# Seven batches of unread identity products in TensorE's queue of a four-layer graph network

## The chip, the cores and the metric

The kernel runs on the eight cores of one Trainium2 chip, four on each of its two dies. Each core does the same program on 16 graphs of its own, without talking to the others. The metric is the device time of the slowest core, in microseconds. The kernel before took 355.74 us, the median of three runs (354.12 to 357.97).

## The reference

128 graphs of 128 nodes with 256 features pass four layers, each added to its input: an attention network with two stages and two linear maps (layer 0), a four-head graph attention (1), a four-head dot-product attention with projections (2), and an attention with a bilinear score (3). What TensorE's last jobs compute is layer 3:

```python
h = jnp.maximum(_layernorm(x, axis=-1), 0.0)
h1 = jnp.einsum('bnc,cd->bnd', inp, W1)
h2 = jnp.einsum('bnc,cd->bnd', inp, W2)
h3 = jnp.einsum('bnc,cd->bnd', inp, W3)
e = jnp.einsum('bnd,bmd->bnm', h1, h2)
e = jax.nn.leaky_relu(e, ALPHA)
e = jnp.where(adj[None, :, :] > 0, e, NEG_INF)
attention = jax.nn.softmax(e, axis=-1)
h_prime = jnp.einsum('bnm,bmd->bnd', attention, h3)
return jax.nn.relu(h_prime)
```

Its first jobs are the start of layer 0, the same normalisation followed by `relu(x @ mlp1_w + mlp1_b)` and by `h = out @ W_fc`, whose attention scores need `h @ a`.

## The kernel before

A core holds 16 graphs as 8 units of 2 graphs (u = 0 to 7). All four layers of a unit are cut into jobs of TensorE, each of which fills one of the eight banks of accumulation memory and is emptied by VectorE or ScalarE. The jobs of all units are woven into one order per engine, written out by hand at the end of each engine's block. `BANK_JOBS` lists for each bank the jobs that use it, one after another. An engine runs its list in order; a semaphore wait stops everything behind it on that engine.

A job function on TensorE first waits for its data (for instance `S["axn_ready"]`, VectorE's normalised rows), then calls `claim`, which waits until the bank's last job has been taken out and returns the bank, and then issues its matmuls. A wait goes onto the next instruction issued. float32r products are split in three (helper `three`, L407, L408, L409: high by high, high by low, low by high). Transposes are products with the identity `ident` (helper `transposes`, L418). A plain float32 product is two records in the trace, a transpose one.

The jobs that matter here:
- `warm` (L481): twelve products of the identity with itself into bank 7 at the very start, before any data is there.
- `xt(u)`: four transposes of the normalised input, after VectorE's `a_normalise` (L1024). ScalarE and then VectorE (`xt_lo`, L1040) take them out and split them in high and low.
- `m1(u, j)`: the first projection, 12 matmuls for each j, 24 for a unit. It waits for `xt` to be taken.
- `h1(u, g)`: the second projection, 12 long matmuls for each of the two graphs.
- `s1(u)` (L504): one float32 product of `ones` with the diagonals of scores, after VectorE's `diag` (L1072).
- `p(u, 0)`: two transposes of the normalised attention, L418.
- `x_c(u)`, `g_c(u)`, `h_c(u)`, `s_c(u)`, `p_c(u)`, `y_c(u)`: layer 3, with the bank jobs 3x, 3g, 3h, 3s, 3p and 3y. 3x is transposes, 3g and 3h projections, 3s the scores (L667, L671). Then ScalarE and VectorE do the softmax and GpSimd its last product (L1346), 3p transposes it (taken out by ScalarE, L904), 3y is the last product (L684). VectorE adds it to x (L1220) and the queue of SyncE stores.

TensorE begins with warm(0, 0); warm(0, 1); xt(0); m1(0, 0); m1(0, 1); xt(1); m1(1, 0); m1(1, 1); h1(0, 0); h1(0, 1); xt(2); fold(0, 0); xt(3); s1(0); h1(1, 0); h1(1, 1); p(0, 0), and ends with x_c(7); g_c(7); h_c(7); s_c(7); p_c(7); y_c(7).

Of the kernel before, what the change touches and what calls it, by code (L numbers as in the profile page):

```python
# [98 lines left out]
ROW_PAIRS = (  # L99
    "brow:0:0 brow:2:0 brow:4:0 brow:6:0",  # L100
    "brow:1:0 brow:3:0 brow:5:0 brow:7:0",
)


def gnn_stack_kernel(nc, ins, out):
# [3 lines left out]
    UNITS, N, _ = ins["x"].shape  # L109
    HID = ins["a_fc"].shape[0] // 2  # L110
    HEADS = 4
    P = 128
# [10 lines left out]
    with ctx:  # L123
        def sb(name, shape, dt=f32):
            return ctx.enter_context(nc.sbuf_tensor(name, shape, dt))
# [18 lines left out]
        ident = sb("ident", [P, P])  # L144
# [28 lines left out]
        def flat(tile):  # L173
            return tile[:, :, :].rearrange("p a b -> p (a b)")
# [7 lines left out]
        for table in (PAGE_TILES, ROW_PAIRS):  # L182
            for i, tiles in enumerate(table):
                previous = None
                for text in tiles.split():
                    name, u, k = text.split(":")
# [3 lines left out]
        def tile(name, u, k=0):  # L190
            return (pages_r if name in F32R_TILES else pages)[page_of[name, u, k]][:, :]
# [74 lines left out]
        bank_of, before = {}, {}  # L266
        for i, jobs in enumerate(BANK_JOBS):
            previous = None
            for text in jobs.split():
                name, u, k = text.split(":")  # L270
# [4 lines left out]
        def at(u, n, k):  # L275

            return u * n + k + 1
# [4 lines left out]
        def taken(name, u, k=0):  # L282
            return J[name].taken, at(u, J[name].n, k)
# [45 lines left out]
        w_loaded = [(sem(f"w_part{i}_loaded"), 16) for i in range(HC + FC)]  # L329
        w_loaded += [(sem("w_mlp2_hand_loaded"), 16 * 3)] * 3 + [(sem("w_l1_loaded"), 16)] + [(sem("w_late_loaded"), 16 * 5)] * 5  # L330
        SPLIT = {(name, c): i + 1 for i, (name, _, cs) in enumerate(w_parts) for c in range(cs.start, cs.stop)}

        f_plan = [("w_l1T", staged(tile("f", 0, 0)), None, l1_a, fah_w, FC, FC, 2 * HEADS),
# [10 lines left out]
        with nc.Block() as block:  # L344
            @block.sync
            def _(sp):
                def load_x(u):
                    sp.dma_start(flat(x[u]), ins["x"][u]).then_inc(x_loaded[u], 16)

                def load_weight(name):  # L350
                    for i, (n, w, cs) in enumerate(w_parts):
                        if n == name:
                            step = w[0].shape[2]
                            sp.dma_start(tile("w", i), ins[name][:, cs.start * step:cs.stop * step]).then_inc(w_loaded[i][0], 16)

                def load_fold(j):
                    left, st, right, right_st, w, kc, dc, n, loaded = f_plan[j]
                    if right:
                        sp.dma_start(right_st, ins[right]).then_inc(loaded, 16)
                    for s, part in enumerate(st):  # L360
                        sp.dma_start(part, ins[left][:, s * W:(s + 1) * W]).then_inc(loaded, 16)

                load_x(0)
                load_weight("w_mlp1")
                sp.dma_start(vectors[:, :], ins["vectors"]).then_inc(vectors_loaded, 16)
                load_x(1)
                load_weight("w_fc")
                sp.dma_start(flat(fc_a), ins["a_fc"].rearrange("(a n) -> a n", a=1).to_broadcast([P, 2 * HID])).then_inc(fc_a_loaded, 16)
                load_x(2)
                load_weight("w_mlp2")  # L370
                sp.dma_start(adj_i, ins["adj"]).then_inc(adj_loaded, 16)
                load_weight("w_hand")
                load_x(3)
                sp.dma_start(flat(rows), ins["rows"].rearrange("(a n) -> a n", a=1).to_broadcast([P, 4 * F])).then_inc(rows_loaded, 16)
                load_fold(0)
                load_weight("w_l1")
                load_x(4)
                for name in ("w_q", "w_k", "w_v", "w_o", "w_h3"):
                    load_weight(name)
                load_fold(1)  # L380
                for u in range(5, UNITS):
                    load_x(u)
                for u in range(UNITS):
                    sp.wait_ge(*taken("3y", u))
                    sp.dma_start(out[u], flat(x[u])).then_inc(out_stored, 16)
                sp.wait_ge(out_stored, 16 * UNITS)

            @block.tensor
            def _(pe):
                def claim(name, u, k=0):  # L390

                    job = before[name, u, k]
                    if job:
                        pe.wait_ge(*taken(*job))
                    return bank_of[name, u, k]

                def need_split(u, name, c):
# [66 lines left out]
                def fold(u, j):  # L464
                    left, st, right, right_st, w, kc, dc, n, loaded = f_plan[j]
                    psum = claim("fold", 0, j)
                    if not right:
                        pe.wait_ge(vectors_loaded, 16)
                    pe.wait_ge(loaded, 16 * (len(st) + (1 if right else 0)))
                    for k in range(kc):  # L470
                        for d in range(dc):
                            last = nc.tensor.matmul(psum[:, k * n:(k + 1) * n], stage_rows(st, d, dc)[:, k * P:(k + 1) * P],
                                                    cols(right_st, dc)[:, d, :], start=d == 0, stop=d == dc - 1)
                    last.then_inc(J["fold"].full, 1)
# [9 lines left out]
                def xt(u):  # L484
                    pe.wait_ge(S["axn_ready"], at(u, 1, 0))
                    if u == 0:
                        pe.wait_ge(ident_ready, 2)
                    psum = claim("xt", u)
                    transposes(psum, [cols(tile("axn", u), G)[:, g, c * P:(c + 1) * P] for c in range(FC) for g in range(G)]).then_inc(J["xt"].full, 1)

                def m1(u, j):
                    pe.wait_ge(*taken("xt", u))
                    psum = claim("m1", u, j)
                    project(psum, mlp1_w, halves("ain", u), FC, (2 * j, 2 * j + 1), (u, "w_mlp1")).then_inc(J["m1"].full, 1)
# [220 lines left out]
            def _(act):  # L715
                def weight_hi(u, i):
                    _, w, cs = w_parts[i]
                    act.wait_ge(*w_loaded[i])
                    nc.scalar.activation(w[0][:, cs, :], cols(tile("w", i), cs.stop - cs.start), ACT.Copy).then_inc(w_hi_ready, 1)
# [228 lines left out]
            def _(dve):  # L948
# [8 lines left out]
                def weight_lo(u, i):  # L957
                    _, w, cs = w_parts[i]
                    dve.wait_ge(w_hi_ready, i + 1)
                    nc.vector.tensor_tensor(w[1][:, cs, :], cols(tile("w", i), cs.stop - cs.start), w[0][:, cs, :], ALU.subtract).then_inc(w_split, 1)  # L960
# [446 lines left out]
```

## Time and profile before

| | us |
|---|---|
| median of the timed runs | 355.74 |
| profiled execution, its own time | 358.04 |
| its span, core 3, the slowest | 356.3 |
| shortest span, core 6 | 351.1 |
| TensorE matmul busy, core 3 | 331.6 (93%) |
| VectorE busy | 285.7 (80%) |
| ScalarE busy | 262.6 (74%) |
| GpSimd busy | 116.2 (33%) |

The span runs from the first to the last instruction of a core. A busy time is the time in which an engine has an instruction under way; a matmul's end is modelled, and back-to-back matmuls overlap in their records, so their spacing is told by their starts. The granted clock is the share of TensorE's full 2.4 GHz that it was given; it has two levels here, 1.0 and 0.5. Where no level is on record yet, at the very start, the profile prints 1.00, although the lengths of the records tell otherwise.

### The profile page before, as it was taken

The numbers are of one execution on the slowest core, as the hardware profiler recorded it, in microseconds if no ns is written. First come the engines' busy times: TensorE is split into PE (matmuls) and PEld (weight loads), VectorE is DVE, ScalarE is ACT, GpSimd is POOL, SyncE is SP. The second block draws the span as 40 slices with busy tenths as digits, with TensorE's granted clock in tenths as the row PEclk, the third lists the DMA queues.
The fourth block names the chain that finished last, engine by engine and source line by source line (L and its number), as shares of the span: only waits on it lengthen the run. The fifth ranks groups of instructions, "written<-read, shape, count | busy, mean of one in ns | idle before, by whom it ended". The sixth has DMA issues, their size and how long they took to land. (4 is left out here: it accounts for less than half of the span.)

```text
span 356.3 us, 7616 instructions; the slowest of 8 cores (351.1 to 356.3 us)
## 1 busy us (share of the span) xinstructions
PE 331.6 (93%) x2520; PEld 300.3 (84%) x2520; DVE 285.7 (80%) x779; ACT 262.6 (74%) x776; POOL 116.2 (33%) x154
## 2 busy tenths in 40 slices
PE   5698999999999999998999799999989999999973
PEld 5586998999798899997998699889988988989961
DVE  6578899999999669998899969997894976682531
ACT  3554985889985899698943998699579789565531
POOL 2120021132206052633434251424453382362220
PEclk9878999999999999999999999999999999999996
DMA  7994000000000000000000000000000000200010
GB/s 139 345 271 140 1 2 0 3 2 1 0 3 1 2 3 0 3 3 0 0 2 3 1 2 0 3 3 0 2 0 4 2 0 2 89 3 31 29 61 29
DMA packets 5510, 10.53 MB, mean 30 GB/s; under 512 B 736, under 2 KB 864, under 8 KB 5472
## 3 DMA queue, kind: packets, MB, share of 16 engines
q1 hardware_dynamic: 5472, 10.04, 9.2%
q8 instruction: 21, 0.34, 0.4%
q14 instruction: 17, 0.14, 0.1%
HBM read 7.94 MB, written 2.10 MB: 28 GB/s over the span
## 5 line engine op out<-in xcount | busy, mean ns | idle before, releaser
L418 PE MATMUL bank<-ident,page 128*128 128x128 f32 x336 | 47.5, 277 | 8.7 <-DVE page L1024 4.6
L1316 POOL TENSOR_TENSOR page<-page,stat 128x512 f32<-128x512 f32 x32 | 35.8, 1121 | 53.1 <-DVE stat L1161 30.1
L418 PEld LDWEIGHTS bank<-ident,page 128*128 128x128 f32 x336 | 37.5, 141 | 14.0 <-DVE page L1024 7.0
L407 PE MATMUL bank<-page_f32r,mlp_w_hi 128*128 128x256 f32 x128 | 39.9, 312 | 3.0 <-DVE page_f32r L1040 2.8
L408 PE MATMUL bank<-page_f32r,mlp_w_hi 128*128 128x256 f32 x128 | 37.2, 290 | 0.0
L409 PE MATMUL bank<-page_f32r,mlp_w_lo 128*128 128x256 f32 x128 | 37.2, 290 | 0.0
L1291 POOL TENSOR_TENSOR stat<-stat,eps_t 128x2 f32<-128x2 f32 x32 | 8.3, 259 | 88.4 <-DVE stat L1019 88.4
L1306 POOL TENSOR_TENSOR page<-page,stat 128x256 f32<-128x256 f32 x16 | 10.8, 672 | 61.5 <-DVE stat L1081 61.4
L1024 DVE TENSOR_SCALAR page<-x,stat 128x256 f32<-128x256 f32 x64 | 28.2, 482 | 1.9 <-POOL stat L1293 1.6
L407 PEld LDWEIGHTS bank<-page_f32r,mlp_w_hi 128*128 128x128 f32 x128 | 25.4, 199 | 4.4 <-DVE page_f32r L1040 3.3
L407 PE MATMUL bank<-fc_w_hi,page_f32r 128*128 128x512 f32 x64 | 26.9, 420 | 0.0
L839 ACT ACTIVATE page<-bank,stat 128x128 f32<-128x128 f32 x64 | 22.6, 381 | 5.2 <-DVE stat L1156 5.2
L408 PE MATMUL bank<-fc_w_lo,page_f32r 128*128 128x512 f32 x64 | 25.8, 403 | 0.0
L408 PEld LDWEIGHTS bank<-page_f32r,mlp_w_hi 128*128 128x128 f32 x128 | 25.5, 199 | 0.3
L409 PE MATMUL bank<-fc_w_hi,page_f32r 128*128 128x512 f32 x64 | 25.7, 401 | 0.0
L409 PEld LDWEIGHTS bank<-page_f32r,mlp_w_lo 128*128 128x128 f32 x128 | 25.5, 199 | 0.0
L839 ACT ACTIVATE page<-page,stat 128x128 f32<-128x128 f32 x64 | 24.9, 408 | 0.0
L1293 POOL TENSOR_TENSOR stat<-stat,pow_t 128x2 f32<-128x2 f32 x32 | 23.7, 742 | 2.5
L1015 DVE BATCH_NORM_STATS2 stat<-x 128x6 f32<-128x256 f32 x64 | 23.7, 412 | 0.5 <-DMA x<-in_x 0.4
L1065 DVE SCALAR_TENSOR_TENSOR page<-page,fc_a 128x512 f32<-128x512 f32 x32 | 22.4, 736 | 1.3 <-ACT page L744 1.2
L847 ACT ACTIVATE page<-bank 128x512 f32<-128x512 f32 x32 | 17.8, 605 | 3.8 <-PE bank L418 3.7
L744 ACT ACTIVATE page<-bank 128x512 f32<-128x512 f32 x16 | 9.4, 599 | 12.1 <-PE bank L409 12.0
(210 smaller groups left out, 1154.1 us busy)
## 6 DMA issues: line engine op xcount, KB each, us to landing
x<-in_x SPq DMA_DIRECT2D x8, 256.0 KB, 9.9
out<-x SPq DMA_DIRECT2D x8, 256.0 KB, 2.0
page<-in_w_mlp SPq DMA_DIRECT2D x4, 256.0 KB, 6.1
page<-in_w_fc SPq DMA_DIRECT2D x4, 256.0 KB, 9.0
fc_a<-in_a_fc SPq DMA_DIRECT2D x1, 512.0 KB, 9.8
rows<-in_rows SPq DMA_DIRECT2D x1, 512.0 KB, 11.4
page<-in_w_hand SPq DMA_DIRECT2D x1, 256.0 KB, 8.9
page<-in_w_l1T SPq DMA_DIRECT2D x1, 256.0 KB, 11.8
```

The costliest lines, as they stand in the source:

```text
L407: nc.tensor.matmul(psum, lhs[0], rhs[0], start=start, stop=False)
L408: nc.tensor.matmul(psum, lhs[0], rhs[1], start=False, stop=False)
L409: return nc.tensor.matmul(psum, lhs[1], rhs[0], start=False, stop=stop)
L418: last = nc.tensor.transpose(psum[:, i * P:(i + 1) * P], s, ident[:, :])
L839: last = nc.scalar.activation(z[:, h * N:(h + 1) * N], src[:, h * N:(h + 1) * N], ACT.Exp, bias=row_max(u)[:, g * HEADS + h:g * HEADS + h ...
L847: nc.scalar.activation(tile(f"bpt{l}", u, g), bank(f"{l}p", u, g)[:, :], ACT.Copy).then_inc(J[f"{l}p"].taken, 1)
L1015: last = nc.vector.bn_stats(st[:, g, :], src[:, g, :])
L1024: last = nc.vector.tensor_scalar(xn[:, g, :], src[:, g, :], mv[:, g, 0:1], rs[:, g:g + 1], ALU.subtract, ALU.mult)
L1065: last = nc.vector.scalar_tensor_tensor(out=unused[:, 0:a.shape[2]], in0=h, scalar=1.0, in1=a[:, k, :], op0=ALU.mult, op1=ALU.mult, accum_ ...
L1293: return nc.gpsimd.tensor_tensor(rs, ve, pow_t[:, :], ALU.pow)
L1306: nc.gpsimd.tensor_tensor(z, z, spread(row_inv(u)[:, 0:G]), ALU.mult).then_inc(S[f"a{which + 1}_norm"], 1)
L1316: nc.gpsimd.tensor_tensor(z, z, spread(row_inv(u)[:, g * HEADS:(g + 1) * HEADS]), ALU.mult).then_inc(S[f"b{l}_norm"], 1)
```

## The change

`claim` gets a table of seven jobs and a number for each. When one of them claims its bank, it now does that many products of the identity with itself, 128 by 128 in float32, into the first 128 columns of that bank, behind the wait for the bank. Nobody reads them: the job's own first product starts the bank anew. They are 5 ahead of m1(0, 0), 7 ahead of xt(1), 5 ahead of m1(1, 0), 7 ahead of s1(0), 5 ahead of 3g(7), 10 ahead of 3p(7) and 2 ahead of 3y(7): 41 in all.

```diff
+IDLE_PRODUCTS = (
+    "xt:1:0:7 m1:1:0:5 m1:0:0:5 s1:0:0:7 3g:7:0:5 3p:7:0:10 3y:7:0:2"
+)
...
             def _(pe):
+                idle_products = {}
+                for text in IDLE_PRODUCTS.split():
+                    name, u, k, n = text.split(":")
+                    idle_products[name, int(u), int(k)] = int(n)
+
                 def claim(name, u, k=0):
 
                     job = before[name, u, k]
                     if job:
                         pe.wait_ge(*taken(*job))
+                    for _ in range(idle_products.get((name, u, k), 0)):
+                        nc.tensor.matmul(bank_of[name, u, k][:, 0:P], ident[:, :], ident[:, :], start=True, stop=True)
                     return bank_of[name, u, k]
```

All lines below it move down by 12; L406 is the new product, L418 becomes L430, L407 to L409 become L419 to L421, L684 becomes L696.

On TensorE, at xt(1) and the start of m1(1, 0), the kernel before has these rows (s_axn_ready is VectorE's normalised input, jxt_taken the emptied transposes):

```order
L418 MATMUL bank<-ident,page 128x128 [waits s_axn_ready]
L418 MATMUL bank<-ident,page 128x128 x3
L407 MATMUL bank<-page_f32r,mlp_w_hi 128x256 [waits jxt_taken]
L408 MATMUL bank<-page_f32r,mlp_w_hi 128x256
L409 MATMUL bank<-page_f32r,mlp_w_lo 128x256
```

and with the change:

```order
L406 MATMUL bank<-ident 128x128 [waits s_axn_ready]
L406 MATMUL bank<-ident 128x128 x6
L430 MATMUL bank<-ident,page 128x128 x4
L406 MATMUL bank<-ident 128x128 [waits jxt_taken]
L406 MATMUL bank<-ident 128x128 x4
L419 MATMUL bank<-page_f32r,mlp_w_hi 128x256
L420 MATMUL bank<-page_f32r,mlp_w_hi 128x256
L421 MATMUL bank<-page_f32r,mlp_w_lo 128x256
```

The waits have moved from the job's first matmul to the first idle product; the job's own work stands behind all of them.

At the end of TensorE's list, from s_c(7) on, the kernel before has (s_c_norm is GpSimd's last product of the softmax, j3p_taken ScalarE's copy of its transposes):

```order
L667 MATMUL bank<-mask_gt,ident_bf 128x256 [waits j2y_taken,s_c_whole,j3g_taken]
L671 MATMUL bank<-page 128x128 x4
L418 MATMUL bank<-ident,page 128x128 [waits j3h_taken,s_c_norm]
L418 MATMUL bank<-ident,page 128x128
L684 MATMUL bank<-page 128x256 [waits j3p_taken,j3h_taken]
L684 MATMUL bank<-page 128x256
```

and with the change:

```order
L679 MATMUL bank<-mask_gt,ident_bf 128x256 [waits j2y_taken,s_c_whole,j3g_taken]
L683 MATMUL bank<-page 128x128 x4
L406 MATMUL bank<-ident 128x128 [waits j3h_taken,s_c_norm]
L406 MATMUL bank<-ident 128x128 x9
L430 MATMUL bank<-ident,page 128x128 x2
L406 MATMUL bank<-ident 128x128 [waits j3p_taken,j3h_taken]
L406 MATMUL bank<-ident 128x128
L696 MATMUL bank<-page 128x256 x2
```

Here too the products stand between the wait and the job's own matmuls. The other engines' lists are the same as before.

## Rows read from the trace of the kernel before

**Rows 1.** List of cores: span and mean granted clock of TensorE.

```profile
core 0: 352.6 us, clock 0.990
...
core 2: 354.0 us, clock 0.980
core 3: 356.3 us, clock 0.976
...
core 6: 351.1 us, clock 0.990
```

**Rows 2.** Stretches, core 3: length, busy of PE, PEld, DVE, ACT, POOL, clock, DMA.

```profile
9.00:18.00 9.00, 5.56 (x38) 5.12 (x37) 5.32 (x13) 5.27 (x11) 0.89 (x2) 0.83 1.01 346
...
27.00:36.00 9.00, 7.34 (x34) 5.76 (x33) 7.41 (x25) 3.99 (x11) 1.11 (x3) 0.81 0.40 130
...
200.00:250.00 50.00, 47.73 (x407) 44.17 (x406) 44.12 (x118) 44.35 (x134) 19.79 (x24) 1.00 0.01 1
...
347.00:356.30 9.30, 2.85 (x7) 1.46 (x6) 1.28 (x3) 1.65 (x6) 0.61 (x1) 0.63 0.07 28
```

**Rows 3.** Timeline, core 3, TensorE: start, length, what, idle before and its releaser.

```profile
1.85 4.30 PE L481 MATMUL bank<-ident 128*128 128x128 f32 x24 [1.85 <-POOL pow_t L1285]
...
13.81 0.66 PE L418 MATMUL bank<-ident,page 128*128 128x128 f32 x4 [2.03 <-DVE page L1024]
15.88 0.58 PE L407 MATMUL bank<-page_f32r,mlp_w_hi 128*128 128x256 f32 x1 [1.41 <-DVE page_f32r L1040]
...
26.93 0.60 PE L418 MATMUL bank<-ident,page 128*128 128x128 f32 x4
...
30.47 0.70 PE L504 MATMUL bank<-page,ones 128*128 128x256 f32 x2 [1.66 <-DVE page L1072]
...
38.28 0.38 PE L418 MATMUL bank<-ident,page 128*128 128x128 f32 x2
```

**Rows 4.** The same on core 6: m1(1), xt(2), s1(0), p(0, 0).

```profile
15.92 0.39 PE L407 MATMUL bank<-page_f32r,mlp_w_hi 128*128 128x256 f32 x1 [1.71 <-DVE page_f32r L1040]
...
24.37 0.60 PE L418 MATMUL bank<-ident,page 128*128 128x128 f32 x4
...
27.91 0.70 PE L504 MATMUL bank<-page,ones 128*128 128x256 f32 x2 [1.66 <-DVE page L1072]
...
34.10 0.38 PE L418 MATMUL bank<-ident,page 128*128 128x128 f32 x2
```

**Rows 5.** The same on core 2: m1(0) at its start, xt(1), p(0, 0).

```profile
9.69 0.58 PE L407 MATMUL bank<-page_f32r,mlp_w_hi 128*128 128x256 f32 x1 [1.60 <-DVE page_f32r L1040]
...
14.98 1.04 PE L418 MATMUL bank<-ident,page 128*128 128x128 f32 x4
...
37.08 0.38 PE L418 MATMUL bank<-ident,page 128*128 128x128 f32 x2
```

**Rows 6.** Line L481, core 3, in 1.8:4.7 and 4.75:6.2: ns min/median/max, first and last start.

```profile
L481 PE MATMUL bank<-ident x13: 357/421/582, 1.9 to 4.6; 128*128 128x128 f32 x13
...
L481 PE MATMUL bank<-ident x13: 274/275/421, 4.4 to 5.9; 128*128 128x128 f32 x13
```

**Rows 7.** Timeline, core 3, the end: TensorE and VectorE's last addition.

```profile
339.96 1.13 PE L684 MATMUL bank<-page 128*128 128x256 f32 x4 [0.47 <-ACT page L904]
...
342.94 0.39 PE L407 MATMUL bank<-page_f32r,bil_w_hi 128*128 128x256 f32 x1 [1.41 <-DVE page_f32r L1207]
...
346.03 1.06 PE L671 MATMUL bank<-page 128*128 128x128 f32 x8
...
349.82 0.69 PE L418 MATMUL bank<-ident,page 128*128 128x128 f32 x2 [2.73 <-POOL page L1346]
...
350.98 2.07 PE L684 MATMUL bank<-page 128*128 128x256 f32 x4 [0.47 <-ACT page L904]
...
353.09 0.69 DVE L1220 SCALAR_TENSOR_TENSOR x<-bank,x 128x512 f32<-128x512 f32 x1 [4.02 <-PE bank L684]
```

**Rows 8.** The same on core 6: 3p(7) and 3y(7).

```profile
345.61 0.44 PE L418 MATMUL bank<-ident,page 128*128 128x128 f32 x2 [2.73 <-POOL page L1346]
346.52 1.39 PE L684 MATMUL bank<-page 128*128 128x256 f32 x4 [0.47 <-ACT page L904]
```

## The prediction

> **What bounds the kernel now.** I read the list of cores first. The time is that of the slowest of eight cores, and they run the same program on equal work, yet core 6 needs 351.1 us and core 3 needs 356.3, with mean granted clocks of 0.990 and 0.976 [rows 1]. So I looked for where TensorE's clock is granted at half. The stretches of core 3 show 0.83 at 9 to 18 us, 0.81 at 27 to 36 and 0.63 in the last nine, and full clock in the stretch of the middle that is shown, where TensorE works 47.73 of 50 us [rows 2]. The middle is bound by TensorE and runs alike on every core; the cores differ by what the clock does at the two ends.
>
> TensorE's own order of time then gives two marks. p(0, 0), the first pair of transposes of an attention, starts at 38.28 us on core 3, 34.10 on core 6 and 37.08 on core 2 [rows 3 to 5]. From there to the end of the span it is 356.3 - 38.28 = 318.0, 351.1 - 34.10 = 317.0 and 354.0 - 37.08 = 316.9 us [rows 1]. A front that is 4.2 us later ends 4.2 us later, and a last micro-second more where the last product runs at half clock. So I price the change as a delay of p(0, 0) plus what is added behind 3g(7).
>
> **What one idle product costs.** The trace has them already: the twelve at L481 are 24 records, two for a product [rows 3]. At half clock 13 records start between 1.9 and 4.6 us, 0.22 apart; once the clock is up a record is 275 ns long instead of 421 [rows 6]. At full clock the nearest rows are the four products of the same size at L671: eight records in 1.06 us, each 0.28 long by its like at L481, so starts 0.11 apart [rows 6, 7]. A product thus holds TensorE 0.22 us at full clock and 0.44 at half. All 41 are 9.0 us at full clock.
>
> **Where they stand.** The rows of order decide the sign. The product carries the wait (s_axn_ready, jxt_taken, s_c_norm), and the job's own work stands behind it. TensorE therefore still idles through the wait, then does the products, and only then what others wait for. Nothing is filled except what a later job had to wait for anyway. Place by place, for core 3:
> - m1(0, 0), 5 products, 1.1 us. The projection ends 1.1 later, but xt(1) waits 2.03 us for VectorE, whose normalising does not depend on m1 [rows 3]. Cost 0 here. Core 2 has no idle there (24 half-clock records run from 9.69 into the transposes at 14.98 [rows 5]), so it pays 1.1 us, or 2.2 at half clock.
> - xt(1), 7 products, 1.54 us, and m1(1, 0), 5 products, 1.1 us. Both sit between VectorE's signal and TensorE's answer, and m1(1) is behind both: +2.64. Against it, core 3 ran m1(1) at half clock after the idle 2.03 and 1.41 us: 15.88 to 26.93 is 11.05 us, where core 6 took 15.92 to 24.37, 8.45 [rows 3, 4]. With TensorE busy 1.1 us longer ahead of xt(1) and 1.54 inside the gap, I expect this stretch at full clock: -2.60. Net 0.
> - s1(0), 7 products, 1.54 us, behind a wait of 1.66 us for the diagonal. The dense h1(1) follows in either kernel, so the products fill no idle; they only put more work where the clock is already low. From s1(0) to p(0, 0) is 7.81 us on core 3 and 6.19 on core 6, which kept its clock [rows 3, 4]. The idle that precedes is untouched, so I leave that 1.62 as it is: +1.54.
>
> For core 3 the front costs about 1.5 us: p(0, 0) at 39.8. Core 2 lost its clock before m1(0), gains nothing back, and gets 1.1 + 2.64 + 1.54 = 5.3: p(0, 0) at 42.4, or 43.5 with the first five at half clock. The slowest core sets the time. I take 41.2, near the middle of 39.8 and 42.4, since such an early fall need not meet a core in each run: +2.9 on the slowest.
> - 3g(7), 5 products at full clock: +1.1. The g and h projections and s(7) follow without a pause.
> - 3p(7), 10 products, after 2.73 us of idle [rows 7]: 2.2 us at full clock, 4.4 at half. On core 3 the transposes behind that wait are already slow (0.69 us against 0.44 on core 6), so there it is 4.4; on core 6 the clock fell during the last products, 1.39 us against 2.07 at half and 1.13 at full [rows 7, 8], so with about a quarter of their work left: near 347.3, 1.7 us after the wait's end at 345.61. With such a fall eight products pass at full clock and two at half: 1.76 + 0.88 = 2.6.
> - 3y(7), 2 products, after 0.47 us: 0.44 or 0.88; I take 0.88, half clock by then. The last two products themselves stay at 2.07 as on core 3.
>
> Nothing covers these: behind them stand only VectorE's last addition, 353.09 us, and the store. Tail: 1.1 + 2.6 + 0.9 = +4.6, between 2.5 (all at full clock: 1.1 + 2.2 + 0.44, less 1.2 regained: transposes 0.69 to 0.44, last products 2.07 to 1.13) and 6.4 (1.1 + 4.4 + 0.88).
>
> **The sum.** 2.9 + 4.6 = +7.5 us. The profiled execution took 358.04 us, 1.7 more than its span, so it would take 365.5; but it lies above the three timed runs (354.12 to 357.97), which I read as the same kernel with kinder clocks, so the shift goes on their median: 355.74 + 7.5 = 363.2. VectorE, ScalarE, GpSimd and the queues have the same instructions in the same order, each later by what it waits for.
>
> **A rule of the skill.** The Trainium skill, "TensorE: Matmul & The Clock Gate", section "Why this matters for your kernels", says that idle gaps between bursts of matmuls make the clock fall back, so that bursts should follow closely. The trace agrees in that core 3's fall comes after the idle at 11.8 to 15.9 us. By that rule, if these products closed the gaps, the change would end as the third rival below. The same page, section "Step-by-step: what each phase is for", says that only weight loads are pulled ahead and matmuls stay in program order, which speaks against it: products behind a wait cannot run in it.
>
> **The rivals.**
> 1. *Nothing is regained and the tail meets half clock at once.* For it: all three half-clock stretches follow idle that the products do not shorten. Core 2's front, 42.4 to 43.5 against 38.28, is +4.1 to +5.2; the tail is +6.4. Time 366 to 367.3.
> 2. *The front is absorbed in the middle.* TensorE idles 2.27 of 50 us in the stretch at 200 us [rows 2], for others' results. If those came no later, a later front would shrink there. Against: 4.2 us of front went through undiminished from core 6 to core 3. Only the tail is left: 355.74 + 4.6 = 360.3.
> 3. *Not slower by more than 1%: the clock holds.* One mechanism: TensorE's longer bursts keep the clock up wherever core 3 lost it. The front is 0 + 1.54 - 1.62, about 0, and the tail 2.5: 358.2, +0.7%. It decides when about 4.4 of the 5.4 us that half clock costs core 3 (2.60 + 1.62 + 1.2) are regained, on every core, as one core is enough to lose. Against: the idle ahead of s1(0) and of 3p(7) remains whole.
> 4. *Faster.* Even rival 3 ends above today's time. It needs rivals 2 and 3 together and more, for instance a better start on all cores.
>
> **Chances.** My forecast 0.56 (its own range 359.8 to 367: front +1.6 to +5.2, tail +2.5 to +6.4), rival 1 0.18, rival 2 0.09, rival 3 0.13, rival 4 0.04. The range 358.8 to 367.3 leaves out rivals 3 and 4 and some of the upper end. About 1% is what a measurement of this kernel can tell from no change; so faster by over 1% has 0.04, within 1% 0.13, slower 0.83.
>
> **What would show it.** In the changed profile the idle ahead of xt(1), m1(1, 0), s1(0), 3g(7), 3p(7) and 3y(7) should be as long as now (1.41 and 2.73 us where no other queue is involved), with the products behind it and not in it; 2 records each, 0.11 or 0.22 us apart. The idle ahead of xt(1) may shrink by up to 1.1 us through m1(0, 0). m1(1) should run at 0.12 us a record. p(0, 0) should start at 39.8 or later on all cores, and from p(0, 0) to 3g(7) nothing should change. From the end of L671 of s(7) to the last addition there should be 3 to 5 us more. I am wrong if the clock stays up from p(7) to the end on all cores, or if the time from p(0, 0) to 3g(7) shrinks.

## The result, and the profile after

The changed kernel takes 364.19 us (median; 362.9 to 365.1 over four runs) against 356.86 for the kernel before (354.12 to 358.2 over four runs, three of them those behind the 355.74 above): 1.021 times as long, 95% interval 1.014 to 1.029. A later run of it, on another occasion, gives 1.0247 (1.0233 to 1.0261). The forecast of 363.2 lies 1 us below, inside its range; the shift was forecast at +7.5 us and is +7.3 in the first comparison and +8.7 in the later one. The +7.3 rests on only four runs of the kernel before. Its medians in the experiments below, over 9 to 28 runs, are 355.48 to 355.79, against which 364.19 is 8.4 to 8.7 us more: the change costs about one micro-second more than was forecast.

| | before | after |
|---|---|---|
| median of the runs, us | 356.86 | 364.19 |
| profiled execution, its own time | 358.04 | 362.9 |
| its span (slowest core) | 356.3 (core 3) | 361.1 (core 5) |
| shortest span | 351.1 | 358.7 |
| TensorE matmul records | 2520 | 2602 |
| TensorE busy | 331.6 | 338.1 |
| GpSimd, ScalarE, VectorE busy | 116.2, 262.6, 285.7 | 117.8, 262.6, 285.6 |

The profiled executions are not typical of either side: before, it was among the slowest of its kernel, after, the fastest. Their difference of 4.9 us is smaller than that of the medians. The list of cores of the changed kernel:

```profile
core 0: 358.9 us, clock 1.000
core 1: 358.7 us, clock 1.000
core 2: 360.3 us, clock 0.995
...
core 5: 361.1 us, clock 0.989
```

To be read beside [rows 1]: the mean clocks of the eight cores lay between 0.976 and 0.991 and now lie between 0.989 and 1.000. The cores have drawn together, from 5.2 us apart to 2.4, and all of them are later than any core was before. So the products did hold the clock, and cost more than that gave.

The costliest groups of instructions in the changed kernel's profile show where. The columns are busy time and mean length, then the idle time just ahead of the group and what ended most of it:

```profile
L406 PE MATMUL bank<-ident 128*128 128x128 f32 x82 | 13.5, 325 | 9.1 <-DVE page_f32r L1052 2.8
```

82 records are the 41 products. Ahead of them TensorE was idle for 9.1 us. None of this idle time was filled: the products start when it is over. The timeline of TensorE on core 5, in the columns of [rows 3]:

```profile
9.30 1.38 PE L406 MATMUL bank<-ident 128*128 128x128 f32 x10 [1.41 <-DVE page_f32r L1052]
...
13.54 1.83 PE L406 MATMUL bank<-ident 128*128 128x128 f32 x14
15.21 0.60 PE L430 MATMUL bank<-ident,page 128*128 128x128 f32 x4
17.22 1.38 PE L406 MATMUL bank<-ident 128*128 128x128 f32 x10 [1.41 <-DVE page_f32r L1052]
...
26.79 0.60 PE L430 MATMUL bank<-ident,page 128*128 128x128 f32 x4
...
30.32 1.83 PE L406 MATMUL bank<-ident 128*128 128x128 f32 x14 [1.66 <-DVE page L1084]
31.99 0.60 PE L516 MATMUL bank<-page,ones 128*128 128x256 f32 x2
...
37.92 0.38 PE L430 MATMUL bank<-ident,page 128*128 128x128 f32 x2
```

The idle times of 1.41 and 1.66 us stand unchanged beside those of [rows 3], and behind each now come the products: 1.67 us at xt(1) (13.54 to 15.21) and as much at s1(0) (30.32 to 31.99), at full clock, 0.24 us each. The idle ahead of xt(1), 2.03 us on core 3 before, is gone here. The five products of m1(0, 0) have taken 1.14 us of it; the rest is no work of theirs: m1(0, 0) starts 0.64 us later on this core (9.30 against 8.66), and VectorE begins to normalise the next unit 0.27 us earlier (12.76 against 13.03). From s1(0) to p(0, 0) it is 5.93 us; [rows 3] had 7.81 and [rows 4] 6.19.

The end of the same core, in the columns of [rows 7]:

```profile
342.50 1.38 PE L406 MATMUL bank<-ident 128*128 128x128 f32 x10 [1.41 <-DVE page_f32r L1219]
...
350.49 4.64 PE L406 MATMUL bank<-ident 128*128 128x128 f32 x20 [2.73 <-POOL page L1358]
354.92 0.64 PE L430 MATMUL bank<-ident,page 128*128 128x128 f32 x2
356.03 1.01 PE L406 MATMUL bank<-ident 128*128 128x128 f32 x4 [0.47 <-ACT page L916]
356.88 1.03 PE L696 MATMUL bank<-page 128*128 128x256 f32 x4
357.95 0.69 DVE L1232 SCALAR_TENSOR_TENSOR x<-bank,x 128x512 f32<-128x512 f32 x1 [8.20 <-PE bank L696]
```

and of core 0, whose clock never fell there:

```profile
350.88 2.50 PE L406 MATMUL bank<-ident 128*128 128x128 f32 x20 [2.73 <-POOL page L1358]
353.22 0.38 PE L430 MATMUL bank<-ident,page 128*128 128x128 f32 x2
...
354.62 1.03 PE L696 MATMUL bank<-page 128*128 128x256 f32 x4
```

The ten products of 3p(7) hold TensorE for 4.43 us on core 5, at half clock, and 2.34 on core 0, at full. The last product then takes 1.03 us on both, as on all eight cores, where it took 2.07 in [rows 7]. On core 5 the transposes behind the ten are still slow (0.64 us); on core 3 the clock comes back within the ten, and they are fast:

```profile
350.21 3.99 PE L406 MATMUL bank<-ident 128*128 128x128 f32 x20 [2.73 <-POOL page L1358]
354.04 0.38 PE L430 MATMUL bank<-ident,page 128*128 128x128 f32 x2
```

Between the marks, core 3 before against core 5 after: p(0, 0) starts at 38.28 and 37.92 us, so between these two cores the front shows no cost. From there to the first instruction of 3g(7) it is 304.66 and 304.58 us, the same. From 3g(7) to the last addition it is 10.15 and 15.45 us, +5.3. The front's cost does not show in this pair, only in the many runs below.

### The profile page after: what moved, and what is told of

Read it like the earlier page. It is cut to its first block and busy times, and to the rows that moved or that the text cites. A ratio compares the mean times of both kernels' runs of the same rounds, so it can differ in the third digit from the quotient of the medians.

```text
span 361.1 us, 7779 instructions; the slowest of 8 cores (358.7 to 361.1 us)
## 1 busy us (share of the span) xinstructions
PE 338.1 (94%) x2602; PEld 308.1 (85%) x2602; DVE 285.6 (79%) x779; ACT 262.6 (73%) x776; POOL 117.8 (33%) x154
## 5 line engine op out<-in xcount | busy, mean ns | idle before, releaser
L430 PE MATMUL bank<-ident,page 128*128 128x128 f32 x336 | 47.3, 277 | 4.3 <-DVE page L1036 3.0
L430 PEld LDWEIGHTS bank<-ident,page 128*128 128x128 f32 x336 | 37.7, 141 | 9.2 <-DVE page L1036 5.1
L419 PE MATMUL bank<-page_f32r,mlp_w_hi 128*128 128x256 f32 x128 | 38.8, 303 | 0.2 <-DVE page_f32r L1117 0.2
L420 PE MATMUL bank<-page_f32r,mlp_w_hi 128*128 128x256 f32 x128 | 36.1, 282 | 0.0
L421 PE MATMUL bank<-page_f32r,mlp_w_lo 128*128 128x256 f32 x128 | 36.1, 282 | 0.0
L419 PE MATMUL bank<-fc_w_hi,page_f32r 128*128 128x512 f32 x64 | 26.2, 409 | 0.0
L1305 POOL TENSOR_TENSOR stat<-stat,pow_t 128x2 f32<-128x2 f32 x32 | 24.9, 778 | 2.5
L419 PEld LDWEIGHTS bank<-page_f32r,mlp_w_hi 128*128 128x128 f32 x128 | 24.4, 190 | 1.1 <-DVE page_f32r L1117 0.6
L421 PE MATMUL bank<-fc_w_hi,page_f32r 128*128 128x512 f32 x64 | 25.1, 391 | 0.0
L420 PE MATMUL bank<-fc_w_lo,page_f32r 128*128 128x512 f32 x64 | 25.0, 390 | 0.0
L420 PEld LDWEIGHTS bank<-page_f32r,mlp_w_hi 128*128 128x128 f32 x128 | 24.4, 191 | 0.3
L421 PEld LDWEIGHTS bank<-page_f32r,mlp_w_lo 128*128 128x128 f32 x128 | 24.4, 190 | 0.0
L406 PE MATMUL bank<-ident 128*128 128x128 f32 x82 | 13.5, 325 | 9.1 <-DVE page_f32r L1052 2.8
L406 PEld LDWEIGHTS bank<-ident 128*128 128x128 f32 x82 | 12.0, 230 | 10.8 <-DVE page_f32r L1052 3.3
```

The lines of the kernel that those rows point to most:

```text
L406: nc.tensor.matmul(bank_of[name, u, k][:, 0:P], ident[:, :], ident[:, :], start=True, stop=True)
L419: nc.tensor.matmul(psum, lhs[0], rhs[0], start=start, stop=False)
L420: nc.tensor.matmul(psum, lhs[0], rhs[1], start=False, stop=False)
L421: return nc.tensor.matmul(psum, lhs[1], rhs[0], start=False, stop=stop)
L430: last = nc.tensor.transpose(psum[:, i * P:(i + 1) * P], s, ident[:, :])
L1305: return nc.gpsimd.tensor_tensor(rs, ve, pow_t[:, :], ALU.pow)
```

## The experiments

All use three marks: p(0, 0), the time from s1(0) to p(0, 0), and the last product L684 (L696 with the change). "Half-clock time" below is worked out from the runs' mean clocks, 2 x (1 - clock) x span, averaged over cores; the kernel before has 8.4 us of it, the changed kernel 3.9. It tells how long the clock was low, not what was lost: it includes time at the end in which TensorE has little or nothing left to do (core 2 with the front alone, 350 to 356 us: clock 0.50, TensorE busy 2.07 us). Ratios are to the kernel before on the same chip.

### The front alone, and the tail alone

```diff
-    "xt:1:0:7 m1:1:0:5 m1:0:0:5 s1:0:0:7 3g:7:0:5 3p:7:0:10 3y:7:0:2"
+    "xt:1:0:7 m1:1:0:5 m1:0:0:5 s1:0:0:7"
```

> Only the four places at the front (24 products), the tail as before. Theory A (the products cost their own length behind the wait, and what clock they save at m1(1) and h1(1) pays part of it back): p(0, 0) on the slowest core at 38.3 to 40 us as in the changed kernel (37.6 to 39.7), time about 1.5 to 3 us over the kernel before. Rival B (the front is free, its cost was paid by the clock entirely, and all of the loss is the tail's): no difference to the kernel before within 1 us.

Measured: 358.9 us against 355.79, 1.008 (1.005 to 1.011), +3.1. p(0, 0) starts at 37.7 to 39.4 us. This is theory A, at the upper edge of its time. What the profile pair had hidden shows in the spread: all eight cores are at 355.7 to 357.1, where cores of the kernel before reach 351. Half-clock time is 7.2 us, most of it at the end. On core 2 the tail reads:

```profile
349.31 0.69 PE L430 MATMUL bank<-ident,page 128*128 128x128 f32 x2 [2.73 <-POOL page L1358]
350.47 2.07 PE L696 MATMUL bank<-page 128*128 128x256 f32 x4 [0.47 <-ACT page L916]
```

Seven of the eight cores have a last product of 2.07 or 2.08 us in this profile, against two of eight in the profile before.

```diff
-    "xt:1:0:7 m1:1:0:5 m1:0:0:5 s1:0:0:7 3g:7:0:5 3p:7:0:10 3y:7:0:2"
+    "3g:7:0:5 3p:7:0:10 3y:7:0:2"
```

> Only the three places at the end (17 products), the front as before. Theory A: 4 to 5 us over the kernel before: 1.1 at 3g(7), 2.3 to 4.4 at 3p(7), 0.5 to 0.9 at 3y(7), less up to 1.2 for a faster last product. Rival B (the tail holds all of the loss): about 7 us over it.

Measured: 360.92 us, 1.0125 (1.009 to 1.016), +5.1: just above theory A's 4 to 5, and well under the rival's 7. The two halves add up, 3.1 + 5.1 = 8.2 against 8.7 for all seven in the later run. Core 3 shows how the price of the ten depends on where the clock falls, here in their midst:

```profile
348.88 3.54 PE L406 MATMUL bank<-ident 128*128 128x128 f32 x20 [2.73 <-POOL page L1358]
352.22 0.63 PE L430 MATMUL bank<-ident,page 128*128 128x128 f32 x2
```

With the front as it was, 5 of 8 cores again took 7.55 to 7.8 us from s1(0) to p(0, 0).

### 3p(7) alone

```diff
-    "xt:1:0:7 m1:1:0:5 m1:0:0:5 s1:0:0:7 3g:7:0:5 3p:7:0:10 3y:7:0:2"
+    "3p:7:0:10"
```

> Only the ten products ahead of 3p(7), behind its wait. Theory A: 2.3 us at full clock or up to 4.4 where the clock falls, less up to 1.0 for a last product at full clock (1.03 instead of 2.07): 2.5 to 3.5 us over the kernel before, so that 3g(7) and 3y(7) account for the other 1.6 of the tail's 5.1. Rival: the fall stays to the end as before and the cost is 4.4 or more.

Measured: 358.3 us against 355.74, +2.6; the ratio of 1.006 (1.003 to 1.009) puts it at 1.2 to 3.0 us. This is theory A's figure, at its lower edge. The traces give the split of the tail where no core's clock falls. From the first instruction of 3g(7) to the last addition it is 8.97 us before (core 4), 11.24 here (core 1) and 12.80 with all seventeen products (core 0 of the changed kernel): 2.3 us for the ten, and 1.6 for the seven at 3g(7) and 3y(7). Six of the eight cores had the clock up through the ten. On the other two the ten took 3.84 and 4.43 us. Core 7 is the one core here whose last product is still partly slow:

```profile
345.23 4.64 PE L406 MATMUL bank<-ident 128*128 128x128 f32 x20 [2.73 <-POOL page L1358]
349.66 0.63 PE L430 MATMUL bank<-ident,page 128*128 128x128 f32 x2
350.77 1.39 PE L696 MATMUL bank<-page 128*128 128x256 f32 x4 [0.47 <-ACT page L916]
```

### The five products of m1(0, 0)

```diff
-    "xt:1:0:7 m1:1:0:5 m1:0:0:5 s1:0:0:7 3g:7:0:5 3p:7:0:10 3y:7:0:2"
+    "xt:1:0:7 m1:1:0:5 s1:0:0:7 3g:7:0:5 3p:7:0:10 3y:7:0:2"
```

> The changed kernel without the five products ahead of m1(0, 0), the other six batches as they are. Theory A of the prediction (those five run in time that xt(1) waits for anyway): the same as all seven. Rival (they push xt(1) on most cores, since the idle ahead of it is short, and double where the clock falls early): 1 to 2 us under all seven.

> The changed kernel unaltered, to stand beside the run without the five products at m1(0, 0) on the same chip: about 364 us, 8.3 over the kernel before, the sum of the front alone (+3.1) and the tail alone (+5.1).

Measured on one chip, beside a kernel before of 355.48 us: 363.77 without the five (1.0235, interval 1.021 to 1.026), 364.19 with them (1.0247, 1.023 to 1.026), near the 364 expected. The difference of 0.4 us is within what these runs can tell apart, so the five cost little or nothing, as the first theory has it; a cost of up to about one micro-second is not excluded.

### Who keeps the clock up at h1(1)

In the profile before, 7 of 8 cores took 7.4 to 7.8 us from s1(0) to p(0, 0), in the one after none (5.9 all). The forecast had left this loss in place, so it had to be looked into.

```diff
-    "xt:1:0:7 m1:1:0:5 m1:0:0:5 s1:0:0:7 3g:7:0:5 3p:7:0:10 3y:7:0:2"
+    "xt:1:0:7 m1:1:0:5 m1:0:0:5"
```

> The front without the seven products at s1(0). Tells who kept the clock up at h1(1), where 7 of 8 cores fell in the profile before and none in the profile after. If the products at s1(0) did it, the fall is back here (s1(0) to p(0, 0) near 7.7 us on most cores) and the time is equal to the front alone; if the products at xt(1) and m1(1, 0) did, it stays away (6.2 us) and the time is 1.5 us under the front alone.

Measured: 359.33 us, 1.008 (1.005 to 1.0105), the same ratio as the front with s1(0). The fall is back on 4 of 8 cores (core 1: 29.76 to 37.56, 7.8 us) and absent on 4 (6.2 us). So the products at s1(0) have a part in it, and what they hold about pays for their length.

```diff
-    "xt:1:0:7 m1:1:0:5 m1:0:0:5 s1:0:0:7 3g:7:0:5 3p:7:0:10 3y:7:0:2"
+    "s1:0:0:7"
```

> Only the seven products ahead of s1(0), behind its wait. If they are what holds the clock at h1(1) (theory A after the four earlier runs), s1(0) to p(0, 0) is about 5.9 us on most cores, where 7 of 8 cores took 7.4 to 7.8 before; the 1.54 us of products and the 1.5 regained cancel, and the time equals the kernel before within 1 us. If the earlier batches are needed too (rival), most cores fall again and the time is 1.5 us over it.

Measured: 357.46 us against 355.74, 1.0044 (1.002 to 1.006), +1.7, which is what the rival said. The mark alone would have misled, since from s1(0) on it reads 5.9 to 6.8 us. The clock still fell on 6 of 8 cores between 26 and 30 us; the seven products took the half-clock time in the place of h1(1). Core 3:

```profile
28.91 3.05 PE L406 MATMUL bank<-ident 128*128 128x128 f32 x14 [1.65 <-DVE page L1084]
31.75 1.06 PE L516 MATMUL bank<-page,ones 128*128 128x256 f32 x2
```

2.84 us for seven products instead of 1.67. Behind the wait they do not hold the clock by themselves. With the three earlier batches as well, the fall is rare: 0 of 8 cores in the changed kernel's first profile, 2 of 8 in its second, 1 of 8 in the front alone; without the five of m1(0, 0) it is 3 of 8. Why both are needed was not settled.

### The same products ahead of the wait for data

The bank is claimed first and the products are issued, then the job waits for its data. `fill` stands first in `xt`, `m1`, `s1`, `g_c`, `p_c` and `y_c`:

```diff
-                    for _ in range(idle_products.get((name, u, k), 0)):
-                        nc.tensor.matmul(bank_of[name, u, k][:, 0:P], ident[:, :], ident[:, :], start=True, stop=True)
                     return bank_of[name, u, k]
 
+                def fill(name, u, k=0):
+
+                    if (name, u, k) in idle_products:
+                        psum = claim(name, u, k)
+                        for _ in range(idle_products[name, u, k]):
+                            nc.tensor.matmul(psum[:, 0:P], ident[:, :], ident[:, :], start=True, stop=True)
+
...
                 def p_c(u):
+                    fill("3p", u)
                     pe.wait_ge(S["c_norm"], at(u, 1, 0))
```

> The same 41 products into the same banks, but issued ahead of the job's wait for its data, behind the wait for the bank alone. Theory A (the place behind the wait costs the time, not the products): they run inside the idle of 1.41 to 2.73 us, the job starts when its data are there, the clock falls less, and the time is at or under the kernel before (353 to 357). At s1(0) and 3p(7) the products (1.6 and 2.3 us at full clock) just fit. Rival C (41 more products cost their length wherever they stand, through the banks or TensorE's queue): 361 us or more.

Measured: 353.66 us against 355.79, 0.992 (0.989 to 0.995): by the medians 2.1 us faster than the kernel before and 10.5 faster than the same 41 products behind the wait. Rival C falls. The list of cores:

```profile
core 0: 350.7 us, clock 1.000
...
core 4: 350.1 us, clock 1.000
core 5: 351.0 us, clock 1.000
...
core 7: 351.1 us, clock 0.999
```

The eight cores lie within 1.0 us, and the half-clock time is 0.3 us. TensorE on core 3, the core that was slowest before:

```profile
13.52 0.60 PE L435 MATMUL bank<-ident,page 128*128 128x128 f32 x4
13.96 1.28 PE L412 MATMUL bank<-ident 128*128 128x128 f32 x10
...
25.23 0.64 PE L435 MATMUL bank<-ident,page 128*128 128x128 f32 x4
25.71 1.73 PE L412 MATMUL bank<-ident 128*128 128x128 f32 x14
27.53 0.70 PE L524 MATMUL bank<-page,ones 128*128 128x256 f32 x2
...
33.70 0.38 PE L435 MATMUL bank<-ident,page 128*128 128x128 f32 x2
...
341.40 1.06 PE L692 MATMUL bank<-page 128*128 128x128 f32 x8
342.30 2.40 PE L412 MATMUL bank<-ident 128*128 128x128 f32 x20
345.19 0.44 PE L435 MATMUL bank<-ident,page 128*128 128x128 f32 x2 [0.50 <-POOL page L1369]
...
346.10 1.13 PE L707 MATMUL bank<-page 128*128 128x256 f32 x4
```

The kernel before has xt(3) on the same core at

```profile
28.17 0.63 PE L418 MATMUL bank<-ident,page 128*128 128x128 f32 x4
```

Each batch runs where TensorE was idle: from xt(3) to s1(0) it is 27.53 - 25.23 = 2.3 us, as before (30.47 - 28.17), with the seven products now inside. The 2.73 us of idle ahead of 3p(7) have shrunk to 0.50 while the score products (L692) and 3p(7) stand as far apart as before (345.19 - 341.40 = 3.79; [rows 7] has 349.82 - 346.03 = 3.79).

The front's and the tail's batches apart:

```diff
-    "xt:1:0:7 m1:1:0:5 m1:0:0:5 s1:0:0:7 3g:7:0:5 3p:7:0:10 3y:7:0:2"
+    "xt:1:0:7 m1:1:0:5 m1:0:0:5 s1:0:0:7"
```

> The 24 products of the front alone, issued ahead of the wait for data. Theory A: no fall at m1(1) or h1(1) and no added delay, p(0, 0) at 33.3 to 34.3 us on all cores as in the run with all seven ahead, and nearly all of the gain of 2.1 us. Rival: the gain is the tail's, and this equals the kernel before.

```diff
-    "xt:1:0:7 m1:1:0:5 m1:0:0:5 s1:0:0:7 3g:7:0:5 3p:7:0:10 3y:7:0:2"
+    "3g:7:0:5 3p:7:0:10 3y:7:0:2"
```

> The 17 products of the tail alone, issued ahead of the wait for data. Theory A: last product at 1.13 us instead of up to 2.07 and transposes 0.44 instead of 0.69, a gain of 0 to 1 us on the slowest core. Rival: the tail holds the larger part of the 2.1 us.

Measured: 353.97 us for the front, 0.9934 (0.991 to 0.996), and 355.44 for the tail, 0.999 (0.9965 to 1.001), which is no difference that can be told. p(0, 0) starts at 33.1 to 34.3 us on all cores with the front's batches. Without the tail's, five of the eight have a last product of 2.07 us, as core 3 has:

```profile
345.34 0.69 PE L435 MATMUL bank<-ident,page 128*128 128x128 f32 x2 [2.73 <-POOL page L1369]
346.50 2.07 PE L707 MATMUL bank<-page 128*128 128x256 f32 x4 [0.47 <-ACT page L927]
```

and with the tail's alone, core 3 ends

```profile
346.83 0.44 PE L435 MATMUL bank<-ident,page 128*128 128x128 f32 x2 [0.50 <-POOL page L1369]
...
347.74 1.13 PE L707 MATMUL bank<-page 128*128 128x256 f32 x4
```

Last, the front's own parts:

```diff
-    "xt:1:0:7 m1:1:0:5 m1:0:0:5 s1:0:0:7 3g:7:0:5 3p:7:0:10 3y:7:0:2"
+    "s1:0:0:7"
```

> Only the seven products of s1(0), ahead of its wait for the diagonal. Theory A (the clock at h1(1) falls because of the idle just ahead of s1(0), and products inside it prevent that): no fall near 26 to 32 us on nearly all cores, s1(0) to p(0, 0) 6.2 us, time 0.5 to 1.5 us under the kernel before. Rival (the gaps at xt(1) and m1(1) matter for it as well): falls remain on several cores and the time equals the kernel before.

```diff
-    "xt:1:0:7 m1:1:0:5 m1:0:0:5 s1:0:0:7 3g:7:0:5 3p:7:0:10 3y:7:0:2"
+    "xt:1:0:7 m1:1:0:5 m1:0:0:5"
```

> The batches of m1(0, 0), xt(1) and m1(1, 0) ahead of their waits, none at s1(0). Theory A: no fall at m1(0) and m1(1) (none near 9 or 15 us), but the fall near 27 to 32 us on most cores as before, 1.5 us each; time between the kernel before and the front alone ahead of the waits (354.0). Rival: the fall at h1(1) stays away too, and the time is 354.

The clock did in both what theory A says. With s1(0)'s batch alone no core fell at h1(1) (6.2 us on all eight), and one fell earlier, at m1(0). With the other three alone none fell at m1(0) or m1(1), and 7 of 8 fell at h1(1). Core 3 of either, s1(0) and p(0, 0), first with s1(0)'s batch:

```profile
26.70 0.70 PE L524 MATMUL bank<-page,ones 128*128 128x256 f32 x2
...
32.87 0.38 PE L435 MATMUL bank<-ident,page 128*128 128x128 f32 x2
```

and without it:

```profile
27.43 0.70 PE L524 MATMUL bank<-page,ones 128*128 128x256 f32 x2 [1.66 <-DVE page L1095]
...
35.18 0.38 PE L435 MATMUL bank<-ident,page 128*128 128x128 f32 x2
```

6.17 and 7.75 us. In time: 354.73 us, 0.9974 (0.9947 to 1.0002), and 355.22, 0.998 (0.997 to 0.9997), beside 355.73. Both are gains of about half a micro-second to one, at the edge of what can be told.

So what decides at h1(1) is the stretch with the idle of 1.66 us right ahead of s1(0): no core fell with the products in it, 7 of 8 fell with that idle left open and the earlier gaps filled. That stretch also holds little work ahead of the idle (four transposes, eight records of 8 columns, four transposes); no run separates the two. The Trainium skill, "TensorE: Matmul & The Clock Gate", section "Why this matters for your kernels", warns of idle gaps between bursts of matmuls, though of longer ones than this. Here the gaps of the front, 1.41 to 2.03 us on core 3 before, were worth filling: the batches ahead of their waits gain 1.8 us.

## Why the prediction was right, and where it was not

- **The sign and its reason.** Right, and shown: the products stand behind the waits and do not fill them (9.1 us of idle ahead of them), and the same products ahead of the waits make the kernel 2.1 us faster instead of 8.4 slower (364.19 - 355.79).
- **The price of one product.** 0.22 us at full clock and 0.44 at half; measured 0.23 to 0.24 (2.34 us for ten, 1.67 for seven) and 0.44 (4.43 for ten).
- **m1(0, 0): free on core 3, a loss on core 2.** The five ran in time that xt(1) had waited for. As a whole they cost 0.4 us or nothing. On core 2 the loss was smaller than the 1.1 to 2.2 us said: xt(1) starts 0.46 us later (15.44 against 14.98), because only four of m1(0)'s 24 records ran at half clock where all had before. Core 3, whose idle of 2.03 us this step was priced on, had the longest of the eight; the others had 0 to 1.42.
- **xt(1) and m1(1, 0).** The stretch at full clock was expected and came on every core: no fall near 15 us in the changed kernel's profiles.
- **s1(0).** This step failed. "The idle that precedes is untouched, so I leave that 1.62 as it is": the idle is untouched, but the loss, 1.62 us in the forecast, was gone on all 8 cores of the first profile (5.9 us from s1(0) to p(0, 0)) and on 6 of the second. The part of the products at s1(0) in this shows in the front without them (4 of 8 fell), and that they do not manage alone in the run with only them (6 of 8 fell).
- **p(0, 0) at 41.2 us.** Too late by 1.5 us: the latest core is at 39.68. On that core, core 2, the step above makes 1.7 us of the difference to the 42.4 forecast for it (5.90 us instead of 7.62), and m1(0, 0) 0.6. The mark was to be 39.8 or later on all cores; it is 37.55 to 39.68. That the front still costs +3.1 where +2.9 was said is luck in part. In the profile with the front alone p(0, 0) is 2.2 us later than before (38.34 against 36.15, means of the eight cores), and the stretch from 3g(7) to the last addition is 0.75 longer (10.11 against 9.36), since the last product is at half clock on 7 of 8 cores. The forecast had no such term, and whether it is what keeps the cost at +3.1 is not shown: the front without s1(0) has the same ratio, and no core of its profile has a last product longer than 1.28 us.
- **3p(7).** The bounds of 2.2 and 4.4 us were right, 2.34 to 4.43 on the eight cores. The 2.6 us put into the sum was met by no core: five took 2.34, and the three on which the clock fell took 3.74, 3.83 and, on the slowest core, 4.43.
- **"The last two products themselves stay at 2.07".** This failed too. They take 1.03 us on every core of the changed kernel, also on core 5, where the ten ran at half clock throughout. With the ten alone they take 1.13 us on seven cores and 1.39 on one. Without a batch in the tail it depends on the execution: they are at half clock (2.07 us) on two cores of the profile before, on seven with the front alone and on none with the front without s1(0).
- **The tail.** +4.6 forecast, +5.1 measured, with two misses that offset each other: on the slowest core 3p(7) cost 1.8 us more than the sum had, and the last product gave back 1.0 us that the sum left out. 3g(7) and 3y(7) together cost 1.6 us at full clock, where 2.0 was said.

So the sum came out near partly by luck, with two clock steps wrong by 1 to 1.6 us each and 3p(7) too small on the slowest core. Rival 3, the clock held everywhere, is what the clock nearly did (half-clock time 3.9 us instead of 8.4), but it did not bring the time that the rival gave: its 358.2 came from core 3 before, the core that had lost most, in one of the slower executions; a core that had lost less has less to regain.

## What to carry to other kernels

Filler work for an engine's idle time must be issued ahead of the wait that makes the idle time; the list of instructions with their waits shows on which side it stands. Behind the wait it delays the job by its length, less what the clock gives back. A product that needs only a free bank and a constant can be put there, and the number of them fitted to the idle time that the trace shows. Where the slowest of eight cores is the metric, ask what a fall of the clock costs the slowest core of a typical execution, not that of the one profiled.

## What had not been expected of the hardware

- Where the clock fell ahead of 3p(7), it came back within the ten unread products on cores 3 and 6 of the changed kernel (3.83 and 3.74 us for the ten, then transposes at 0.38), and only behind them on core 5 (4.43 us, transposes at 0.64, then a last product at full speed, 1.03).
- Seven products behind the wait of s1(0), alone, left 6 of 8 cores at half clock there; together with seventeen earlier ones, it was 3 of 24 cores in three profiles. Ahead of the wait, the seven were enough alone (0 of 8).
- A batch just ahead also hides the slower start of the first matmul after idle: the last product takes 1.03 us right behind the products and 1.13 after an idle of 0.47 us, both at full clock.
